# Order of the first sums and the first turned weights on ScalarE and VectorE in a four-layer graph network

## What was changed

ScalarE takes out jobs 14 to 21 ahead of its sum of magnitudes of the first row tile instead of four of them behind it. VectorE takes the column means off WQ1T right behind its first row sum, ahead of the largest magnitude of W0T and of its second row sum.

```diff
@@ ScalarE
             for o in range(KD):
                 take_job(slot3(W0T)[:, o, :])
-            sum_abs(0)
             for o in range(KD):
                 take_job(slot3(WQ1T)[:, o, :], total=colsum[:, KD + o:KD + o + 1])
             for o in range(KD):
                 take_job(slot3(WV2T)[:, o, :])
+            sum_abs(0)
             sum_abs(1)
@@ VectorE
             sum_row(0)
+            centre(WQ1T, KD, 18)
             dve.wait_ge(job_taken, 14)
             nc.vector.tensor_reduce(early[:, 0:1], slot(W0T), AX.X, ALU.max, apply_absolute_value=True).then_inc(early_set, 1)
             sum_row(1)
-            centre(WQ1T, KD, 18)
             dve.wait_ge(early_all, 1)
             powers(early_bound[:, :], early_scale[:, :], early_inv[:, :], W_TOP)
```

## What the kernel has to compute

```python
x = layernorm(x + gcn(x, adj, W, b))              # layer 0: dis * adj * dis @ x @ W.T + b
x = layernorm(x + attn1(x, adj, W_Q, W_K, W_V))   # layer 1: softmax((x W_Q)(x W_K)^T * adj / sqrt(512)) @ (x W_V)
x = layernorm(x + attn2(x, adj, Wq, bq, Wk, bk, Wv, bv))   # layer 2
x = layernorm(x + gcn3(x, adj, deg, W, b))        # layer 3
# x is 2708 x 512, adj is 2708 x 2708, weights 512 x 512, all float32
# layer 0 needs deg = adj.sum(axis=1); the kernel also needs the largest magnitudes for its scales
```

## The kernel as it stood

| what | us |
|---|---|
| time, median of 3 (lowest to highest) | 2313.64 (2313.17 to 2313.89) |
| the profiled execution's own time | 2309.98 |
| its span | 2308.4 |
| PE busy | 2261.5 (98%) |
| DVE busy | 1420.3 (62%) |
| ACT busy | 560.5 (24%) |
| chain that ended last: share of PE | 85% |
| chain that ended last: sum of magnitudes (line 971) | 1% |
| PE busy from 45.5 to 53.2 us | 0.00 |
| PE busy from 70 to 130 us | 56.16 of 60 |

### Profiler output for the unedited kernel

One profiled execution on the slowest core, in us unless ns is written; L12 is line 12 of the kernel. 1 busy time (PEld: TensorE's weight loads), 2 busy tenths in 40 slices (PEclk: granted clock), 3 DMA queues, 4 the chain that ended last, 5 costly groups with the idle time before them and its releaser, 6 DMA issues.

```text
span 2308.4 us, 33774 instructions
## 1 busy us (share of the span) xinstructions
PE 2261.5 (98%) x12815; PEld 1153.7 (50%) x12815; DVE 1420.3 (62%) x2670; ACT 560.5 (24%) x743; POOL 162.0 (7%) x291
## 2 busy tenths in 40 slices
PE   6989999999999999999999999999999999999998
PEld 4545555555555555555554555555455554444443
DVE  5796666654677666767676566666666667433332
ACT  3883333222211222121233221221222223200000
POOL 0001111110000000000000000000000000011110
PEclk8999999999999999999999999999999999999999
DMA  9647877860344444344453044443444445233432
GB/s 367 251 189 270 308 274 267 293 221 1 101 126 122 121 125 117 108 118 119 120 174 107 25 140 120 123 116 108 117 118 118 121 113 158 93 135 139 153 143 77
DMA packets 121517, 347.16 MB, mean 150 GB/s; under 512 B 22078, under 2 KB 55870, under 8 KB 103266
## 3 DMA queue, kind: packets, MB, share of 16 engines
q1 hardware_dynamic: 107170, 298.29, 40.3%
q0 software_dynamic: 14256, 47.62, 6.2%
HBM read 209.67 MB, written 78.49 MB: 125 GB/s over the span
## 4 chain that ended last, share of the span: by engine, by line
PE 85%; DVE 5%; SPq 3%; issue 3%; ACT 3%; DMA 2%; POOL 0%; DVEq 0%; ACTq 0%; POOLq 0%
PE bank L911 45%; PE bank L826 22%; PE bank L797 8%; PE bank L811 5%; PE bank L847 2%; SPq L523 2%; PE bank L863 1%; ACT junk L971 1%; DMA arow<-in_adj 1%; DVE cmax L1413 1%; PE bank L738 1%; DVE deg L1204 1%; ACT arow L1074 1%; DVE pT L1353 1%; PE bank L908 0%
## 5 line engine op out<-in xcount | busy, mean ns | idle before, releaser
L911 PE MATMUL bank<-v,pT 128*128 128x512 f16 x5248 | 1159.7, 379 | 2.3 <-DVE pT L1357 1.8
L911 PEld LDWEIGHTS bank<-v,pT 128*128 128x128 f16 x5248 | 511.5, 98 | 587.1 <-issue 4.9
L826 PE MATMUL bank<-xT,qT 128*128 128x512 f16 (+1 forms) x3168 | 617.4, 354 | 0.5 <-DVE qT L1390 0.5
L826 PEld LDWEIGHTS bank<-xT,qT 128*128 128x128 f16 x3168 | 293.2, 98 | 312.3 <-DVE qT L1390 1.0
L1034 ACT ACTIVATE pT<-columns 128x1408 f16<-128x1408 f32 x80 | 110.2, 1377 | 564.5 <-DMA columns<-blocks 564.5
L797 PE MATMUL bank<-w,xT 128*128 128x512 f16 x1056 | 231.8, 379 | 2.0 <-ACT v L1017 1.2
L1074 ACT ACTIVATE arow<-arow,negmax,const 128x2708 f32<-128x2708 f32 x44 | 116.3, 2643 | 372.0 <-DVE negmax L1431 196.8
L1288 DVE STREAM_TRANSPOSE blocks<-arow 128x2688 f32<-128x2688 f32 x40 | 119.1, 2979 | 120.2 <-ACT arow L1074 120.2
L797 PEld LDWEIGHTS bank<-w,xT 128*128 128x128 f16 x1056 | 102.2, 98 | 128.0 <-issue 8.2
L1413 DVE TENSOR_REDUCE cmax<-arow 128x1 f32<-128x512 f32 (+1 forms) x264 | 158.9, 615 | 2.5
L1366 DVE SCALAR_TENSOR_TENSOR pT<-bank,ascale,pT 128x512 f16<-128x512 f32 x132 | 88.0, 679 | 94.6 <-ACT pT L1056 94.0
(11 more groups left out here) (188 smaller groups left out, 1326.8 us busy)
## 6 DMA issues: line engine op xcount, KB each, us to landing
arow<-in_adj SPq DMA_DIRECT2D x67, 1354.0 KB, 6.5
columns<-blocks SPq DMA_DIRECT2D x640, 88.0 KB, 2.1
turned_adjacency<-pT SPq DMA_DIRECT2D x22, 1376.0 KB, 6.3
pT<-turned_adjacency SPq DMA_DIRECT2D x22, 1376.0 KB, 5.8
x_rows<-xn POOLq DMA_DIRECT2D x66, 256.0 KB, 2.4
x_turned<-xt SPq DMA_DIRECT2D x264, 64.0 KB, 4.5
xr<-x_rows POOLq DMA_DIRECT2D x66, 256.0 KB, 3.1
blocks<-x_turned SPq DMA_DIRECT2D x46, 256.0 KB, 5.2
```

The source lines that it names most:

```text
L826: last = nc.tensor.matmul(b[:, 0:w], qT[:, s, qh, k, :], xT[:, xh, k, 512 * c:512 * c + w], start=(n == 0), stop=(n == 3 * KD - 1))
L911: last = nc.tensor.matmul(out_bank[s][:, :], pT[:, s, ph * TILES + k, :], v16[:, k, vh, :], start=(k == 0 and ph + vh == 0), stop=(k == TI ...
```

## Forecast, written ahead of the run

The prediction took VectorE to bound the kernel where the change acts: 2.19 + 2.88 = 5.07 us leave the path, plus 0 to 1 us from the clock. So 2313.64 - 5.6 = 2308.0 us, range 2306.4 to 2309.9.

## Timing with the edit

Change in run time: -0.25%.

The changed kernel takes 2304.62 us (median of 8 runs, 2303.76 to 2306.02). The kernel before, in runs on the same chips, takes 2310.57 us (8 runs, 2308.48 to 2313.89; the first three of these are the 2313.17 to 2313.89 shown above). The ratio is 0.9975 with a 95% interval of 0.9966 to 0.9984: faster by 0.25%, some 5.9 us by the medians (3.7 to 7.9 by the interval). The first three runs of the kernel before are its slowest here; against the median of the other five, 2309.93 us, the difference is 5.3 us.

What follows compares the result with a forecast made beforehand.

Steps and rivals of the forecast that it cites:

- Two operations of VectorE, 2.19 and 2.88 us, leave the path, so the product starts 5.07 us earlier.: On VectorE before the float32 product: largest magnitude and second row sum move behind the column means; product at about 48.2, not 53.2.
- ScalarE has the four W_Q tiles out by about 45.1 us, in time for VectorE.: On ScalarE before the column means: W_Q tiles out near 45.1 us instead of 48.09, before VectorE asks.
- The clock falls all the same, comes back somewhat sooner, and gives 0 to 1 us more.: On TensorE around the float32 product (16.70 us before): half-clock start remains, recovery comes somewhat earlier, giving 0 to 1 us more.
- The scales of the first weight come as before, and ScalarE finishes its two sums by the time the last tile of the product is ready.: On VectorE and ScalarE around the product: scales still at about 54.4 us, sums done in time; turning x starts 5.1 to 6.1 earlier.
- The whole gain at the turning of x is kept to the end.: After x is turned: ScalarE's sums and their loads shift too, then TensorE leads; all of the gain stays, 5.6 us.
- The first buffer of adj is freed some 3 us later, and at worst its reload and the later store of the parked weight hold ScalarE up.: Next reader 20 us on; worst case, collision with full DMA queues holds ScalarE up beyond the gain by 1 us, 2314.6 us.
- The time: 2313.64 less 5.6 gives 2308.0 us, and it will not be lower than 2306.4.: Whole kernel: 2308.0 us, range 2306.4 to 2309.9; faster by over 0.2% 0.76, within 0.2% 0.21, slower 0.03.

## Looking back

### Why the prediction was right in the mechanism and wrong in the time

**The main cause.** VectorE decides when TensorE may start the float32 product of the two turned weights, and the change takes two of its operations, 2.19 and 2.88 us, from ahead of that start. The product started at 48.14 us instead of 53.23, was 1.16 us shorter, and what comes after it moved with it: TensorE turned x 6.24 us earlier and the span became 5.8 us shorter (2308.4 to 2302.6). The two parts of the change need each other. With VectorE's part alone, VectorE waited 1.92 us for ScalarE's tiles, the product started at 50.13, and the kernel took 2307.79 us against 2309.99. With ScalarE's part alone the product started at 52.86 and the kernel took 2310.16. With only the second of VectorE's two operations (2.88 us) moved, and ScalarE's part made as well, the product started at 50.03 and the kernel took 2306.95.

| kernel | product starts | it lasts | x is turned from | time against before |
|---|---|---|---|---|
| before | 53.23 | 16.70 | 70.60 | 0 |
| ScalarE's part alone | 52.86 | 16.20 | 69.75 | +0.2 |
| TensorE's pause filled, order as before | 55.68 | 13.90 | 70.26 | -1.0 |
| one of VectorE's two operations moved | 50.03 | 16.41 | 67.13 | -3.0 |
| VectorE's part alone | 50.13 | 16.27 | 67.09 | -2.2 |
| the whole change | 48.14 | 15.54 | 64.36 | -5.9 |

(Times in us; the last column is the difference of the medians, each kernel against runs of the kernel before on the same chips, 8 for the whole change (2310.57) and 33 for the others (2309.99), and uncertain by some 2 us; the columns in the middle are of one profile each.)

Point by point:

- *Two operations of VectorE, 2.19 and 2.88 us, leave the path, so the product starts 5.07 us earlier.* Right: it started 5.09 us earlier, with the first tile of adj landed at the same time (43.33 and 43.34 us).
- *ScalarE has the four W_Q tiles out by about 45.1 us, in time for VectorE.* Right, and needed: they were out by 43.06 us, 3 us ahead of their reader; with ScalarE's old order VectorE had to wait for them. That they came 2 us ahead of the forecast was the execution's doing: TensorE turned them from 39.54 us instead of 41.80, ahead of anything that the change touches.
- *The clock falls all the same, comes back somewhat sooner, and gives 0 to 1 us more.* Slightly too small: 1.16. The clock fell in the pause (at about 47.8 us), and came back after 3.1 us of the product instead of 5.4. How much of this is the change is not shown: each kernel has one profile, and the time of the stage's first product, where the code is the same in all, differed between profiles by up to 3.04 us (13.97 to 17.01). The forecast took its measure from that first product in the kernel before, which lasted 15.67 us, and that was another case: it began at 13.41 us at full pace, and its clock fell only behind its start (granted clock 0.65 from 14 to 15 us). The Trainium skill, TensorE: Matmul & The Clock Gate, in its table of terms, puts the cost of throttled time at half rate at half of that time; the traces agree: half of 5.4 is 2.7, and the product took 16.70 us before and 13.90 at full clock, 2.8 more. That the clock was the cause of the whole gain is excluded by the kernel before with its pause filled by seven float32 matmuls: its product ran at full clock from its first matmul and was only 2.8 us shorter, about half of the gain; it started 2.45 us late, and the time fell by 1.0 us, less than the measurement resolves.
- *The scales of the first weight come as before, and ScalarE finishes its two sums by the time the last tile of the product is ready.* Right: the sums were done at 63.31 us, and ScalarE took that tile at 63.71.
- *The whole gain at the turning of x is kept to the end.* Nearly. Of the 6.24 us, 5.38 were left when the last tile of adj had landed, because that load took 9.61 us instead of 8.74. At the end of the span 5.8 stood; where the 0.4 us between came back was not traced. In the six profiles the same load took 8.74 to 10.89 us, so this loss may belong to the execution or to the change; no run separates the two.
- *The first buffer of adj is freed some 3 us later, and at worst its reload and the later store of the parked weight hold ScalarE up.* The delay was over-sized and the worst case did not come: the reload was issued at 47.59 us instead of 46.40, 1.2 us later, and the store at 50.67 instead of 50.46, and ScalarE waited for neither.
- *The time: 2313.64 less 5.6 gives 2308.0 us, and it will not be lower than 2306.4.* This is the step that failed, and in its first term: the changed kernel took 2304.62 us. The difference of 5.6 us is within 0.4 of the 5.95 between the medians; the base was too high, and the range held no term for it. 2313.64 was the median of three runs that lay within 0.7 us of each other, but the kernel before measured 2310.57 us over 8 runs and 2309.99 over 33 others, 2307.97 to 2314.05. The profiled execution's own time, 2309.98, stood in the table of before and was already 3.7 us lower. Of the 3.4 us between forecast and result 3.1 are the base (2313.64 less 2310.57) and 0.3 the change; with the median of the five later runs, 2309.93, as the base it would be 3.7 and -0.3, and the gain 5.3 us; the runs do not fix the size of the gain more closely than that. What sets the three first runs apart was not found; five of the 33 later runs of the same kernel, at 2312.56 to 2314.05, lie as high or nearly so.

### What to carry to other kernels

On an engine that feeds another, order the work by who waits for it: an operation that releases the next engine goes ahead of those whose results are wanted later, and the next engine then starts earlier by the sum of the durations put behind it (here 5.07 us by the sum, 5.09 measured). Check that the feeding engine's own inputs come early enough; here VectorE's half of the change alone gave 2.2 us and ScalarE's half nothing, and together they gave 5.3 to 5.9. When a change is worth a quarter of a per cent, forecast the difference apart from the level, and give the level a spread at least as wide as the kernel's runs show, the profiled one included.

### What the runs showed of the hardware that was not expected

The time of TensorE's first stage differs from execution to execution where the code is the same. The first float32 product (32 passes of 512 columns) took 13.97 to 17.01 us in the six profiles. The windows from 16 to 20 us (length, busy time of PE, PEld, DVE, ACT, POOL with the number of instructions, granted clock, DMA share, GB/s) of the kernel with ScalarE's part alone:

```profile
16.00:20.00 4.00, 4.00 (x6) 1.55 (x5) 2.82 (x1) 0.00 (x0) 0.00 (x0) 1.00 1.05 386
```

and of the kernel with the filled pause:

```profile
16.00:20.00 4.00, 4.00 (x11) 1.84 (x10) 2.82 (x1) 0.60 (x1) 0.00 (x0) 1.00 1.05 388
```

Both rows say a granted clock of 1.00, yet one has 6 passes in the 4 us and the other 11 (a pass that only touches the window is counted). The weight loads show the pace without the edges, first of the kernel with ScalarE's part alone and then of the one with the filled pause:

```profile
18.06 0.34 PEld L738 LDWEIGHTS bank<-v,xT 128*128 128x128 f32 x1 [0.52 <-issue]
18.92 0.34 PEld L738 LDWEIGHTS bank<-v,xT 128*128 128x128 f32 x1 [0.52 <-issue]
```

```profile
18.09 0.19 PEld L738 LDWEIGHTS bank<-v,xT 128*128 128x128 f32 x1 [0.24 <-issue]
18.52 0.19 PEld L738 LDWEIGHTS bank<-v,xT 128*128 128x128 f32 x1 [0.24 <-issue]
```

They stand 0.86 and 0.43 us apart, half and full pace. So at the start of a trace the pace of the matmuls is to be read beside the granted clock. The Trainium skill, TensorE: Matmul & The Clock Gate, What's actually happening, says that the number of slow matmuls at the start of one and the same kernel changes from run to run; these traces agree, with loads at half pace until 19.8 us in the one and none after 14.2 us in the other. In the stage that was changed it showed little: with the first product 3.0 us longer than in the other kernel, VectorE still waited until 42.97 us for the first tile of adj, and the W_Q tiles were out by 46.33, 0.4 us after its row sum had ended at 45.95. By these rows the whole change would give up an estimated 0.4 us in such an execution; no run of the whole change with a profile shows it.

Filling the pause from its middle did not help: when the fillers began at 46.50 us, 4.04 us after the last matmul, the clock was already at 1.2 GHz, and under unbroken matmuls it came back only at about 52.7 us. Fillers from the beginning of the pause were not run.
